# Narrow attentions: the first two score pieces of batch b+2 placed ahead of the second scores of batch b+1 in TensorE's row

### What is the reference?

```python
def _L2_xattn_ref(q, k, v, mask, wq, wk, wv, wo, bo):
    ...
    qh = (q @ wq).reshape(N, Lq, HEAD, HEAD_DIM)
    kh = (k @ wk).reshape(N, Lk, HEAD, HEAD_DIM)
    vh = (v @ wv).reshape(N, Lk, HEAD, HEAD_DIM)
    scores = jnp.einsum('nqha,nkha->nhqk', qh, kh)
    scores = jnp.where(mask == 0, jnp.float32(-10000000000.0), scores)
    attn = jax.nn.softmax(scores / math.sqrt(HEAD_DIM), axis=-1)
    out = jnp.einsum('nhqk,nkha->nqha', attn, vh).reshape(N, Lq, D_MODEL)
    return out @ wo + bo
...
x = x + _L0_xattn_ref(_layernorm(x, axis=-1), ctx_1024, ...)
x = x + _L0_ffn_ref(_layernorm(x, axis=-1), ...)
x = x + _L1_xattn_ref(_layernorm(x, axis=-1), ctx_1024, ctx_1024, ...)
x = x + _L1_ffn_ref(_layernorm(x, axis=-1), ...)
x = x + _L2_xattn_ref(_layernorm(x, axis=-1), ctx_1024, ctx_1024, mask_Bx1xSxS2_ik1, ...)
x = x + _L2_ffn_ref(_layernorm(x, axis=-1), ...)
x = x + _L3_xattn_ref(_layernorm(x, axis=-1), ctx_1024, ctx_1024, ...)
x = x + _L3_ffn_ref(_layernorm(x, axis=-1), ...)
```

### What does the change do?

The first two pieces of the first scores move. They stood in the iteration of the batch before theirs, behind `scores_T(b, 0)` and `project(b - 2)`; now they stand one place earlier, as the last work of the iteration before that, ahead of `scores_T(b + 1, 0)`. Their waits (`stacks`: the query stacks, all four quarters of the key stack, and in layer 2 the mask) move with them. The pieces of batch 1 now stand before the loop. No instruction is added or taken away, and the rows of the other engines are as they were.

```diff
             pe.wait_ge(s("kmax_ready").sem, s("kmax_ready").at(4))
+
+            def first_scores(b):
+                stacks(b // 2, 0)
+                scores(b, 0)
+                stacks(b // 2, 1)
+                scores(b, 1)
+            first_scores(1)
             for b in range(B):
                 j, p = b // 2, b % 2
                 more = b + 1 < B
                 scores_T(b, 0)
                 if b >= 2:
                     project(b - 2)
-                if more:
-                    stacks((b + 1) // 2, 0)
-                    scores(b + 1, 0)
-                    stacks((b + 1) // 2, 1)
-                    scores(b + 1, 1)
                 scores_T(b, 1)
...
                 if p and j + 2 < ITERS:
                     pe.wait_ge(s("k_ready").sem, s("k_ready").at(4 * j + 8))
                     front_k(j + 2)
+                if b + 2 < B:
+                    first_scores(b + 2)
             project(B - 2)
```

### Where does the old version spend its time?

The page is one execution under the profiler, slowest core; times in us unless marked ns, Lnnn a source line. Parts: engine busy times, 40 slices in busy tenths (PEclk is TensorE's granted clock), DMA queues, the critical chain, the costliest instruction groups (busy, mean ns, idle before and its releaser), DMA issues. The chain is left out here.

```text
span 1710.9 us, 24871 instructions
## 1 busy us (share of the span) xinstructions
PE 1494.7 (87%) x8213; PEld 1042.7 (61%) x8213; DVE 1201.3 (70%) x2586; ACT 880.9 (51%) x1574; POOL 179.5 (10%) x172
## 2 busy tenths in 40 slices
PE   6999989888699999988979999999999988979407
PEld 5777775555466666566647867756766655545106
DVE  3889875786577676556756576767686567767895
ACT  2656643776366666565632333333333237747893
POOL 2111011112000000111410000000000011130000
PEclk9999999999899999999999999999999999989758
DMA  4000000411113112051202333443344321200001
GB/s 175 1 1 1 0 1 15 115 46 38 56 56 112 57 56 107 23 169 50 57 13 100 144 138 115 173 164 133 124 173 173 147 51 46 52 19 1 0 0 50
DMA packets 37902, 126.19 MB, mean 74 GB/s; under 512 B 10269, under 2 KB 13597, under 8 KB 26782
## 3 DMA queue, kind: packets, MB, share of 16 engines
q1 hardware_dynamic: 37790, 124.78, 21.4%
HBM read 103.38 MB, written 2.49 MB: 62 GB/s over the span
## 5 line engine op out<-in xcount | busy, mean ns | idle before, releaser
L1016 DVE TENSOR_REDUCE mP_a<-psY_a 128x8 f32<-128x512 f32 x192 | 128.2, 688 | 99.8 <-PE psY_a L842 99.6
L760 ACT ACTIVATE probs_a<-psX_a 128x512 f32<-128x512 f32 x192 | 109.0, 595 | 128.6 <-PE psX_a L869 127.8
L1842 ACT ACTIVATE xsh_f<-xs_f 128x512 fp32r<-128x512 f32 x128 | 79.9, 631 | 162.3 <-DVE xs_f L2085 162.2
L1947 PE MATMUL psX_f<-xs_f,wo_f2w 128*128 128x512 f32 x256 | 120.2, 601 | 6.8 <-ACT rwT_f L1831 4.7
L1594 DVE SCALAR_TENSOR_TENSOR g_f<-psU_f,cols_f1w,t_f 128x512 f32<-128x512 f32 (+1 forms) x104 | 78.0, 750 | 61.1 <-ACT t_f L1410 59.3
L1495 PE MATMUL psO_f<-h_f,w_f1w 128*128 128x512 f32 x192 | 98.4, 595 | 0.4 <-DVE h_f L1606 0.4
L1410 ACT ACTIVATE t_f<-psU_f,cols_f1w 128x512 f32<-128x512 f32 (+1 forms) x104 | 71.2, 685 | 52.8 <-PE psU_f L1480 52.1
L869 PE MATMUL psX_a<-xs_a,ks_a 128*128 128x256 f32 x384 | 86.5, 325 | 13.3 <-ACT xs_a L749 13.3
L842 PE MATMUL psY_a<-ks_a,xs_a 96*128 96x256 f32 x384 | 94.3, 347 | 3.5 <-DMA xs_a<-ql_a 1.8
L2089 DVE TENSOR_TENSOR xsl_f<-xs_f,xsh_f 128x512 fp32r<-128x512 f32 x128 | 87.8, 686 | 7.7 <-ACT xsh_f L1842 6.2
L1023 DVE RECIPROCAL heads_a<-psV_a 128x256 f32<-128x256 f32 x48 | 83.9, 1748 | 12.4 <-PE psV_a L882 12.4
(11 more groups left out here) (439 smaller groups left out, 3943.6 us busy)
## 6 DMA issues: line engine op xcount, KB each, us to landing
spread_f<-f_routes SPq DMA_DIRECT2D x16, 1024.0 KB, 5.9
wq_f2w<-f_routes SPq DMA_DIRECT2D x16, 1024.0 KB, 4.7
wk_f2w<-f_routes SPq DMA_DIRECT2D x16, 1024.0 KB, 4.7
wv_f2w<-f_routes SPq DMA_DIRECT2D x16, 1024.0 KB, 4.7
ring_f2w<-f_routes SPq DMA_DIRECT2D x16, 1024.0 KB, 4.8
xs_a<-qh_a SPq DMA_DIRECT2D x168, 64.0 KB, 2.0
xs_a<-ql_a SPq DMA_DIRECT2D x84, 64.0 KB, 2.0
xs_a<-probs_a SPq DMA_DIRECT2D x36, 64.0 KB, 2.0
```

What stands on the lines that cost most here:

```text
L760: nc.scalar.activation(probs[:, b % 2, g, :, :], psX[g % 2][:].rearrange("p (e t) -> p e t", e=2), ACT.Exp, scale=float(dv) ** -0.5).then_ ...
L1016: nc.vector.tensor_reduce(mP[:, b % 2, h // 2, col:col + 8], psY[h % 2][:].rearrange("p (h k) -> p h k", h=8), axis=AX.X, op=ALU.max).then ...
L1842: nc.scalar.activation(xsh[:, e % RING, :], xs[:, e % RING, :], ACT.Copy).then_inc(s("x_high").sem, 1)
L1947: nc.tensor.matmul(psX[:], wo[:, e, :], xs[:, e % RING, :], start=e == 0, stop=e == E - 1)\
```

### What were the times without the change?

| what | value |
|---|---|
| time, median of 3 runs | 1713.32 us |
| profiled execution, span | 1710.9 us |
| TensorE (PE) busy | 1494.7 us, 87% |
| VectorE (DVE) busy | 1201.3 us, 70% |
| ScalarE (ACT) busy | 880.9 us, 51% |
| mean granted TensorE clock | 0.960 |
| TensorE's waits for line 749 (`max_rows`), all layers | 13.3 us in lines 869 and 8.4 us in line 866 |
| TensorE's wait for line 988 (the mask) | 5.2 us, 4 times |
| TensorE's waits for line 1025 (`normalise`) at `project` | 9.9 us, 15 times |

### What did the forecast say?

TensorE's fixed row, stalling between batches in the three narrow attentions, was taken as the bound. Layers 1 and 3 add 3.8 us and layer 2 adds 6: +9.8 us, 1723 us, range 1709 to 1737.

### Did it help?

Slower: a run takes 0.73% more time than it did.

The changed kernel took 1724.96 us (median of 5 runs, 1722.99 to 1728.59) against 1715.17 us for the kernel before in the same comparison: ratio 1.0073, interval [1.0055, 1.0092]. It is slower by about 0.7%.

What follows compares the result with a forecast made beforehand.

Steps and rivals of the forecast that it cites:

- the loss after even batches: Layers 1 and 3: moved first scores wait for the last key quarter; 0.67 us later, 0.25 hidden by VectorE, 0.42 lost.
- the gain after odd batches: Layers 1 and 3: second piece of second scores 0.47 us earlier, but transposes wait for VectorE; 0.15 us won.
- the loss in layer 2: Masked layer: second scores and projection also wait behind the mask, at slow clock; 1.2 us lost, 0.34 won, +6 us.
- the sum for layers 1 and 3: Even-batch loss and odd-batch gain over 14 batch pairs: 14 x 0.27 = +3.8 us.
- The strongest counter-case: VectorE's work covers key and mask waits; odd batches return 0.47 us: 10 us less, 1703 us; faster by over 0.3%: 0.14.
- a low clock there as a risk: Layers 1 and 3: the longer stall could bring TensorE's low clock there too, raising the time; no size given.

### Why was the prediction right?

The prediction was 1723 us, slower, for a measured 1724.96 us. It named the cause. Of its terms, the loss after even batches came out near its size by two parts that missed in opposite directions, the gain after odd batches and the loss in layer 2 came out near theirs, and the sum for layers 1 and 3 was too low. A step below is the time from the start of one copy of the row maxima to the next, one batch, and is named by the batch of the copy that ends it; an even step is one in which TensorE goes from an even batch to the odd one, an odd step the other.

**The main cause: after every even batch the moved first scores wait in TensorE's fixed row for inputs that come later than those of the second scores they now stand before.** In layers 1 and 3 the input is the last quarter of the next key stack, which ScalarE makes only behind the copy of the row maxima; in layer 2 it is also the mask, which VectorE makes behind the division and a layer norm. Waiting there, they hold up the second scores and the projection. Three numbers show it. With the key stack made before the copy, and nothing else altered in the changed kernel, the time fell from 1.0073 to 1.0004 of the kernel before. With the mask made early as well it fell to 0.9932 (1699.24 us). And with only the scores behind odd batches moved, whose inputs are ready, it was 0.998 (interval 0.9959 to 1.0002). The old order with the same early keys and mask took 0.9989, and with the inputs early the moved order is 11.4 us faster than the old one: the order itself is good, its inputs were late. That control does not mean that early inputs alone are worth little. In the old order they took the usual even step of layer 2 from 11.24 to 8.47 us (7.97 with the moved order), and one step, in which the mask operation took 4.66 us instead of 0.42, gave 7.2 us back. In the usual even step of layers 1 and 3 they changed nothing in the old order, 7.38 before and 7.39, so there the early keys help only the moved scores.

**Even batches, layers 1 and 3: 0.42 us lost was predicted** (0.67 us of later work, less 0.25 that VectorE's layer norm hides). Measured in most batches: 7.38 to 7.71 us per step, 0.33 us. The sum is near, its two parts are not, and that is luck. In one such step of layer 1 (TensorE going from batch 4 to 5) the projection before the change ended at 347.35, 0.74 us ahead of the add at 348.09, so a delay of 0.67 us alone would have been hidden.

```profile
346.64 0.71 PE L891 MATMUL psT_a<-ws_a1w,heads_a 128*128 128x128 f32 x4
```

After the change, the projection stands behind the first scores as well as behind the wait. It ended 3.21 us after the start of the copy (353.14 - 349.93), where before it ended 2.24 us after it (347.35 - 345.11): 0.97 us later, not 0.67. VectorE's layer norm hid 0.70 of that, not 0.25, and the add came 0.27 us later (3.25 after the copy's start for 2.98).

**Odd batches, layers 1 and 3: 0.15 us won was predicted**, not the 0.47 us by which TensorE's work comes earlier, because the transposes behind it wait for VectorE to normalise x. Measured: 8.30 to 8.18 us, 0.12, and the transposes after the change do wait for the normalised x.

```profile
345.05 0.63 PE L812 MATMUL psF_a<-ident,xn_a 128*128 128x128 f32 x4 [0.17 <-DVE xn_a L175]
```

In the last step of layers 1 and 3, where no such transposes stand in the row, it is 7.20 to 6.71 and 6.73: there the whole 0.47 comes back. The strongest counter-case, that every odd batch would give back 0.47 us and the kernel reach 1703 us, asked for this in all batches.

**Layer 2: 7 x (1.2 lost - 0.34 won) = +6 us was predicted.** Measured from first to last copy of the maxima: 140.09 to 146.01 us, +5.9. The usual even step lost 1.0 us (11.24 to 12.2), two lost 2.2 and 2.85, the first and last less (0.47 and 0.76), and the usual odd step won 0.37. The longest wait for the mask grew from 1.29 to 2.96 us, and the work behind it, now with the second scores and the projection in it, ran where mask matmuls take 0.65 us instead of 0.39 and the granted clock is 0.50, the lower of its two levels. The Trainium skill, page "TensorE: Matmul & The Clock Gate", section "HAM oscillation — how this bites in real kernels", tells the same pattern: a wait in each turn of a loop lets the clock fall, so that the work behind the wait starts slow in each turn. The trace agrees for layer 2 of the changed kernel, where five of the seven even steps have a mean granted clock of 0.75 to 0.86 and all other steps 1.00; but a wait in each turn does not always bring it, as with only the odd batches' scores moved the same step showed waits of up to 1.29 us and 1.00 in all seven.

**The step that was sized too low: the sum for layers 1 and 3, +3.8 us.** Measured: 113.79 to 118.63 us in layer 1 (+4.8) and 117.18 to 118.44 in layer 3 (+1.3), together +6.1. The sum took all 14 pairs as alike and left the clock out; the text named a low clock there as a risk but gave it no price. It came. In the changed kernel the last first scores behind an even batch (those of batch 14, in layers 1 and 3) stand behind an idle stretch of about 2 us, with no layer norm of x left in VectorE's row to hide it. Timeline and granted clock of layer 1 of the changed kernel:

```profile
414.51 0.71 PE L842 MATMUL psY_a<-ks_a,xs_a 96*128 96x256 f32 x4 [1.99 <-issue]
...
416.39 0.42 DVE L1036 TENSOR_TENSOR x_sb<-x_sb,psT_a 128x256 f32<-128x256 f32 x1 [2.24 <-PE psT_a L891]
```

```profile
415.00:420.00 5.00, 5.00 (x44) 2.84 (x43) 2.31 (x4) 1.19 (x2) 0.00 (x0) 0.66 0.00 0
```

That step took 9.26 us for 7.20 before, 2.1 us lost in each of the two layers, and the step to batch 2 of layer 1 lost 1.8 us more. That the longer wait brought the low clock there, as the prediction feared, is not shown. With the key stack early the step to batch 14 took 7.32 and 6.72 us in layers 1 and 3; but with only the odd batches' scores moved, so without the longer wait, it took 8.74 and 8.50 us and the step to batch 2 of layer 1 took 8.60; and with key stack and mask early it took 8.92 us in layer 1, each of these with a granted clock of about 0.80 in the mean. Layer 3 came out low by chance of the clock: in its step to batch 13 the kernel before had a low-clock stretch (0.50) that the changed one did not, 11.24 against 9.21 us, of which about 0.5 us is the gain of the order that layer 1 shows in the same step (7.86 to 7.38). As such stretches move the time by about 1.5 to 2 us each and come and go between executions, a total that fits as closely as 1723 to 1725 us is in part luck.

### What carries over to other kernels?

Before moving work into a stall of an engine with a fixed row, list each wait that moves with it, and find when each input is made: a stall that waits for an engine can't be filled by work that waits for something the same engine makes afterwards. If it can't, move the making of that input first; here a loss of 0.7% became a gain of 0.7% through two inputs made earlier, with no work taken away. Price the first and last turns of a loop apart from the steady ones, because the work that hides a delay is missing there.

### What did the runs show of the hardware that was not expected?

The lower clock of TensorE is not fixed to a place in the program. In the masked layer the same idle 1.29 us for the mask was followed by mask matmuls of 0.58 and 0.65 us in the kernel before and of 0.38 us in the one with only the odd batches' scores moved, 1.5 us per batch pair between them (11.24 and 9.72 us). In turn that kernel had a low-clock stretch near the end of layer 1 (0.50 granted; the step to batch 14 took 8.74 us) where the kernel before stayed at 1.00 and took 7.20 us. What decides it was not found.

VectorE's mask operation, 0.42 us as a rule, took 5.03 us where GpSimd ran a subtraction of 4.62 us and then a copy of 1.89 us at the same time; with key stack and mask early the step with it took 13.13 us in the changed order, 4.8 more than before the change (8.34), and 15.56 in the old order, 7.2 more. Behind the long wait for the mask the granted clock was low too (0.87 and 0.78 in the mean of the two steps). The Trainium skill, page "SBUF — State Buffer", section "🔬 SBUF: two separate sides", says that VectorE and GpSimd share a pair of ports: a VectorE instruction that needs the pair and a GpSimd one shut each other out, and the one that starts first holds the pair to its end. The trace agrees with a block, but not with its end: the subtraction ended at 831.03, and the mask operation at 833.15, 0.29 us after the copy behind it (832.86). In the old order it again ended 0.29 us after such a copy (838.40 and 838.11). Whether the mask operation needs the shared pair is not shown, and no run took GpSimd's work away to test it.
